# Transformer block on eight cores: rotation in three pieces, requests set some steps behind their input, first loads in the order of need

## The diff under test

- "rope" becomes three events: `rope_cos` (VectorE, in place in `raw`) at tick + 4, `rope_sin` (GpSimd, in place in `swp`) at tick + 5, the sum at tick + 8. The temporary `rt` goes, `raw` and `swp` have 5 buffers each for 4. Q, K, N and B units have deadlines 4 steps earlier.
- The root of the bound (`n_root`) is an event two ticks behind B. The norm's mean, root, normalization and GpSimd's part have ticks 1, 2, 4, 5 (before: 1, 1, 3, 3). Stores of w1, x2, x2t and of the attention output stand later in the list.
- b2 is added in place in `ybuf` and x2 is stored from there; so the next residual load no longer waits for the store and is asked for at tick + 2 (before + 6), while the residual add waits for the store of two tiles before.
- In the first feed-forward block a step counts 3 ticks (before 2), T becomes ready 8 ticks behind W (before 7), and the last W units are released 18 steps behind their last step (before 10).
- At the start only one x block, the first Q and K weights, V weights and a quarter of the tables are loaded ahead; the other loads follow behind the first N and B units, and the first four V units move into the loop.

```diff
...
@@ -40,7 +40,7 @@
     out = []
     for P in range(NSEQ * NPAIR):
         for b in range(NBLK):
-            due, rel = first_step(P, b) - 9, (P - 1) * PER
+            due, rel = first_step(P, b) - 13, (P - 1) * PER
             if P == 7:
                 due = 6 * PER + 7 + 6 * b
             if P == 0:
...
@@ -59,13 +59,13 @@
                 if (s, h) == (1, 1):
                     due, rel = min(due, 10 * PER + 20 + 3 * t), 8 * PER + 32
                 if s == 0 and h == 0 and t < 4:
-                    due = -1
+                    due = 1
                 out.append((due, rel, ("V", s, h, t)))
     for q in range(4):
         out.append((76 + 64 * q, 72 + 64 * q, ("A", q)))
     for n in range(NSEQ * NT):
         s, t = n // NT, n % NT
-        at = 8 * PER + 16 + 16 * t if s == 0 else last_step(15, t // 4) + 10
+        at = 8 * PER + 16 + 16 * t if s == 0 else last_step(15, t // 4) + 18
         due = at + 8 if s == 0 else 700 + 4 * t
         out += [(due, at, ("W", s, t, 0)), (due + 8 - 7 * s, at, ("W", s, t, 1)),
                 (due + 20 - 17 * s, at, ("T", s, t, 0)), (due + 22 - 18 * s, at, ("T", s, t, 1))]
...
@@ -94,7 +94,9 @@
         if kind in "QK":
             plan.append(("qk_evict", u))
             plan.append(("swap", u))
-            at(tick + 5, ("rope", u))
+            at(tick + 4, ("rope_cos", u))
+            at(tick + 5, ("rope_sin", u))
+            at(tick + 8, ("rope", u))
             if kind == "K" and u[2] == 3 and u[1] + 2 < NSEQ * NPAIR:
                 at(tick + 1, ("wqk_load", u[1] + 2))
             if kind == "K" and u[1] == 7:
...
@@ -106,6 +108,7 @@
             plan.append(("n_reduce", u))
         elif kind == "B":
             plan.append(("n_bound", u))
+            at(tick + 2, ("n_root", u))
         elif kind == "V":
             plan.append(("v_evict", u))
             if u[3] == NT - 1 and u[1:3] != (1, 1):
...
@@ -115,28 +118,31 @@
             if u[1] < 3:
                 i = 8 * u[1] + 8
                 at(max(tick + 1, 16 + 8 * i), ("w1_prep", i))
-                at(max(tick + 5, 20 + 8 * i), ("w1_store", i))
+                at(max(tick + 8, 24 + 8 * i), ("w1_store", i))
         elif kind == "W":
             plan.append(("w_add", u))
             if u[3] == 1:
                 n = u[1] * NT + u[2]
                 at(tick + 1, ("ln_mean", u))
-                at(tick + 3, ("ln_norm", u))
+                at(tick + 2, ("ln_root", u))
+                at(tick + 4, ("ln_norm", u))
+                at(tick + 5, ("ln_out", u))
+                at(tick + 9, ("ln_store", u))
                 if n + 2 < NSEQ * NT:
-                    at(tick + 6, ("xres_load", n + 2))
+                    at(tick + 2, ("xres_load", n + 2))
                 if u[1:3] == (0, 15):
-                    at(max(tick + 1, last_step(15, 0) + 8), ("aw_load", 1, 0))
-                    at(max(tick + 1, last_step(15, 1) + 8), ("aw_load", 1, 1))
+                    at(max(tick + 1, last_step(15, 0) + 14), ("aw_load", 1, 0))
+                    at(max(tick + 1, last_step(15, 1) + 14), ("aw_load", 1, 1))
                 if u[1:3] in ((1, 3), (1, 7)):
                     Ts = 2 + u[2] // 4
-                    at(max(tick + 1, last_step(15, Ts) + 8), ("aw_load", 1, Ts))
+                    at(max(tick + 1, last_step(15, Ts) + 14), ("aw_load", 1, Ts))
                 if u[1:3] == (1, 15):
                     for q in range(4, 8):
                         at(tick + 1, ("bw2_load", q))
         elif kind == "T":
             plan.append(("t_evict", u))
             if u[3] == 1:
-                at(tick + 2, ("t_store", u))
+                at(tick + 4, ("t_store", u))
         elif kind == "Z":
             plan.append(("z_evict", u))
             if u[1] == 1:
...
@@ -157,7 +163,7 @@
         if u[0] == "W" and m >= 2:
             return ("T", (m - 2) // NT, (m - 2) % NT, 1) in ended
         if u[0] == "T":
-            return ended.get(("W", u[1], u[2], 1), n) <= n - 7
+            return ended.get(("W", u[1], u[2], 1), n) <= n - 8
         return True
 
     def whole(u, tick):
...
@@ -170,23 +176,21 @@
     plan.append(("x_load", 0, 0))
     plan.append(("wqk_load", 0))
     plan.append(("wv_load", 0, 0))
-    for b in range(1, NBLK):
-        plan.append(("x_load", 0, b))
-    plan.append(("wqk_load", 1))
     for u in (("Q", 0, 0), ("K", 0, 0)):
         whole(u, 0)
-    for t in range(2):
-        whole(("V", 0, 0, t), 0)
+    plan.append(("x_load", 0, 1))
     whole(("N", 0, 0), 0)
-    whole(("V", 0, 0, 2), 0)
-    flush(6)
-    whole(("V", 0, 0, 3), 0)
+    flush(8)
     whole(("B", 0, 0), 0)
+    flush(2)
+    plan.append(("x_load", 0, 2))
+    plan.append(("x_load", 0, 3))
+    plan.append(("wqk_load", 1))
     for i in range(NFC):
         at(12 + 8 * i, ("w1_load", i))
         if i % 8 or i == 0:
             at(16 + 8 * i, ("w1_prep", i))
-            at(20 + 8 * i, ("w1_store", i))
+            at(24 + 8 * i, ("w1_store", i))
         n = 12 * PER + 4 + 19 * i // 4
         at(n, ("w2_load", i))
         at(n + 6, ("w2_prep", i))
...
@@ -236,7 +240,7 @@
                         if u not in ended:
                             forced.add(u)
                             whole(u, n)
-                want = [("rope", ("Q", P, Ts)), ("rope", ("K", P, Ts))]
+                want = [("rope", ("Q", P, Ts)), ("rope", ("K", P, Ts)), ("n_root", ("B", P, Ts))]
                 while any(w in [x[2] for x in later] for w in want):
                     plan.append(later.pop(0)[2])
             plan.append(("score", n))
...
@@ -263,7 +267,8 @@
                 plan.append(("pv", n - 2))
             if n - 2 == last_step(P, Ts):
                 plan.append(("group", P, Ts))
-                at(n + 4, ("group_out", P, Ts))
+                at(n + 5, ("group_out", P, Ts))
+                at(n + 8, ("group_store", P, Ts))
     if open_unit:
         emit_fill(NST + 2, unit_mms(open_unit) - i_mm)
     tick = NST + 4
...
@@ -279,11 +284,11 @@
         for fc in range(NFC):
             plan.append(("f1", u, fc))
             if u == 0:
-                tick += 2
+                tick += 3
                 flush(tick)
                 emit_fill(tick, 12)
         while u == 0 and (order or open_unit):
-            tick += 2
+            tick += 3
             flush(tick)
             emit_fill(tick, 12)
         flush(10 ** 9)
...
@@ -365,9 +370,8 @@
     vbuf = [area(49152 + 24576 * h, 24576) for h in range(2)]
     q_fm = [area(98304 + 8192 * i, 4096) for i in range(2)]
     k_fm = [area(98304 + 8192 * i + 4096, 4096) for i in range(2)]
-    raw = [area(114688 + 1024 * i, 1024) for i in range(4)]
-    swp = [area(118784 + 1024 * i, 1024) for i in range(4)]
-    rt = [area(122880 + 1024 * i, 1024) for i in range(2)]
+    raw = [area(114688 + 1024 * i, 1024) for i in range(5)]
+    swp = [area(119808 + 1024 * i, 1024) for i in range(5)]
     sqb = [area(124928 + 1024 * i, 1024) for i in range(2)] + [
         area(206848 + 1024 * i, 1024) for i in range(2)]
     pt = [area(126976 + 2048 * i, 2048) for i in range(NPT)]
...
@@ -461,9 +465,8 @@
     def sync_prog(e):
         for dst, src in ((ident, identd), (sel, seld), (sel4, sel4d), (maskt, masktd), (b1s, b1r)):
             e.dma_start(out=dst, in_=src).then_inc(SEM["c_small"], 16)
-        for i, c in enumerate((slice(0, 512), slice(512, S))):
-            e.dma_start(out=cosb[:, c], in_=cosd[:, c]).then_inc(SEM["c_cos%d" % i], 16)
-            e.dma_start(out=sinb[:, c], in_=sind[:, c]).then_inc(SEM["c_sin%d" % i], 16)
+        e.dma_start(out=cosb[:, 0:512], in_=cosd[:, 0:512]).then_inc(SEM["c_cos0"], 16)
+        e.dma_start(out=sinb[:, 0:512], in_=sind[:, 0:512]).then_inc(SEM["c_sin0"], 16)
         for ev in plan:
             what = ev[0]
             if what == "swap":
...
@@ -471,12 +474,15 @@
                 if i == 8:
                     e.dma_start(out=b2s, in_=b2b).then_inc(SEM["c_b2"], 16)
                 e.wait_ge(SEM["raw_ev"], i + 1)
-                if i >= 4:
-                    e.wait_ge(SEM["rope_sin"], i - 3)
+                if i == 2:
+                    e.dma_start(out=cosb[:, 512:S], in_=cosd[:, 512:S]).then_inc(SEM["c_cos1"], 16)
+                    e.dma_start(out=sinb[:, 512:S], in_=sind[:, 512:S]).then_inc(SEM["c_sin1"], 16)
+                if i >= 5:
+                    e.wait_ge(SEM["rope"], i - 4)
                 for to, frm in ((0, 32), (32, 0), (64, 96), (96, 64)):
-                    e.dma_start(out=swp[i % 4][to:to + 32, :], in_=raw[i % 4][frm:frm + 32, :]
-                                ).then_inc(SEM["swap%d" % (i % 4)], 16)
-            elif what == "group_out":
+                    e.dma_start(out=swp[i % 5][to:to + 32, :], in_=raw[i % 5][frm:frm + 32, :]
+                                ).then_inc(SEM["swap%d" % (i % 5)], 16)
+            elif what == "group_store":
                 g = ev[1] * NBLK + ev[2]
                 P, Ts = ev[1], ev[2]
```

(60 more changed lines are left out.)

## The computation

```python
Q, K, V = split_heads(x @ Wq.T), split_heads(x @ Wk.T), split_heads(x @ Wv.T)
Q, K = rope(Q), rope(K)              # t * cos + swap_halves(t) * sin
attn = softmax(mask(Q @ K.T / 8)) @ V
x = layernorm(x + attn @ Wo.T)
bw1, bw2 = alpha * sign(w1), alpha * sign(w2)   # alpha: row mean of |w|
x = layernorm(x + gelu(x @ bw1.T + b1) @ bw2.T + b2)
```

## The kernel as it stood

| | |
|---|---|
| time, median of 3 | 2468.51 us (2463.2 to 2589.99) |
| the profiled execution | 2461.9 us, span 2460.4 us |
| cores | 2446.4 to 2460.4 us |
| busy share PE, ACT, DVE, POOL | 83%, 41%, 37%, 28% |
| granted clock of TensorE, mean | 0.917 to 0.920 |

### Its profile

The page is one execution under the profiler, slowest core; times in us unless marked ns, Lnnn a source line. Parts: engine busy times, 40 slices in busy tenths (PEclk is TensorE's granted clock), DMA queues, the critical chain, the costliest instruction groups (busy, mean ns, idle before and its releaser), DMA issues.

```text
span 2460.4 us, 33589 instructions; the slowest of 8 cores (2446.4 to 2460.4 us)
## 1 busy us (share of the span) xinstructions
PE 2051.2 (83%) x9732; PEld 825.3 (34%) x9732; DVE 911.0 (37%) x1412; ACT 1018.0 (41%) x1186; POOL 692.4 (28%) x725
## 2 busy tenths in 40 slices
PE   3887987776888789975777576689999999999998
PEld 1222332222332233321222133334444444444443
DVE  2365556555434544554555342221203020211203
ACT  0455765674655466663555442203040312213040
POOL 2244334335324433454656342210000000000000
PEclk8888989898898899987888788889999999999999
DMA  7132232225234221243434583351111120111101
GB/s 127 55 92 79 70 97 74 75 86 128 47 56 106 65 84 43 83 126 116 129 108 137 170 269 130 103 179 52 43 44 51 36 86 18 69 35 52 43 26 52
DMA packets 104223, 211.48 MB, mean 86 GB/s; under 512 B 15728, under 2 KB 48752, under 8 KB 102384
## 3 DMA queue, kind: packets, MB, share of 16 engines
q1 hardware_dynamic: 97568, 186.27, 23.4%
q0 software_dynamic: 6480, 23.07, 5.8%
HBM read 148.46 MB, written 67.11 MB: 88 GB/s over the span
## 4 chain that ended last, share of the span: by engine, by line
PE 62%; DVE 10%; issue 9%; DMA 7%; POOL 7%; SPq 3%; DVEq 1%; ACT 1%; POOLq 0%; ACTq 0%
PE psS L817 17%; PE psP L840 9%; PE psF L840 9%; PE psP L801 7%; PE psF L719 6%; PE psS L779 5%; PE psF L727 4%; DMA AR<-AR 3%; PE psF L755 3%; POOL AR L642 3%; DVE AR L935 2%; PE psS L785 2%; SPq L477 1%; POOL AR L689 1%; DVE AR L1006 1%
## 5 line engine op out<-in xcount | busy, mean ns | idle before, releaser
L862 ACT ACTIVATE AR<-psS,cols 128x1024 bf16<-128x1024 f32 (+3 forms) x640 | 619.1, 984 | 497.1 <-PE psS L785 251.2
L912 ACT ACTIVATE AR<-psS,b1s,a 128x512 bf16<-128x512 f32 x256 | 199.2, 778 | 673.8 <-PE psS L817 673.8
L817 PE MATMUL psS<-AR 128*128 128x512 bf16 x2048 | 455.6, 384 | 0.0
L719 PE MATMUL psF<-AR 128*128 128x512 bf16 x1024 | 307.0, 414 | 124.3 <-DVEq L937 69.5
L801 PE MATMUL psP<-AR 128*128 128x512 bf16 (+3 forms) x1280 | 367.5, 380 | 22.7 <-DVE AR L1006 21.2
L817 PEld LDWEIGHTS psS<-AR 128*128 128x128 bf16 x2048 | 202.3, 99 | 246.3 <-issue 10.2
L779 PE MATMUL psS<-AR 64*128 64x512 bf16 (+3 forms) x1280 | 245.5, 380 | 36.1 <-DVE AR L952 25.3
L632 POOL TENSOR_TENSOR AR<-AR 128x512 bf16<-128x512 bf16 x128 | 134.6, 1052 | 371.9 <-DVE AR L935 354.4
L694 POOL TENSOR_SCALAR cols<-cols 128x1 f32<-128x1 f32 x32 | 7.0, 220 | 804.6 <-DVE cols L1108 804.6
L840 PE MATMUL psP<-AR 128*128 128x512 bf16 x1024 | 224.9, 380 | 0.0
L840 PE MATMUL psF<-AR 128*128 128x512 bf16 x1024 | 223.6, 379 | 0.0
(11 more groups left out here) (71 smaller groups left out, 1706.9 us busy)
## 6 DMA issues: line engine op xcount, KB each, us to landing
AR<-AR SPq DMA_DIRECT2D x512, 32.0 KB, 1.9
AR<-w1p SPq DMA_DIRECT2D x32, 512.0 KB, 4.0
AR<-xs SPq DMA_DIRECT2D x32, 512.0 KB, 4.5
x_d<-AR SPq DMA_DIRECT2D x32, 512.0 KB, 2.9
AR<-w2p SPq DMA_DIRECT2D x32, 512.0 KB, 4.7
AR<-x_d SPq DMA_DIRECT2D x32, 512.0 KB, 4.2
y<-AR SPq DMA_DIRECT2D x32, 512.0 KB, 2.9
AR<-xp POOLq DMA_DIRECT2D x8, 1024.0 KB, 11.0
```

The costliest lines, as they stand in the source:

```text
L719: mm = e.matmul(ps, wqk[P % 2][kind == "K"][:, i * 128:(i + 1) * 128], x_fm[b][:, i * 512:(i + 1) * 512], start=(i == 0), stop=last)
L817: mm = e.matmul(psS[:, (fc % 4) * 512:(fc % 4 + 1) * 512], bw1[fc // 8][:, dc, (fc % 8) * 128:(fc % 8 + 1) * 128], src[:, :, dc, :], start ...
L862: e.activation(pt[n % NPT].rearrange("p (e q) -> p e q", q=512)[:, :, c0:512], psS[:, o:o + 1024].rearrange("p (e q) -> p e q", q=512)[:, ...
L912: e.activation(h_fm[fc], psS[:, (fc % 4) * 512:(fc % 4 + 1) * 512], AF.Gelu, bias=b1s[:, fc:fc + 1], scale=a1[:, fc:fc + 1]).then_inc(SEM[ ...
```

## Timing with the edit

The kernel now needs 5.3% less time.

The changed kernel takes 2338.2 us (median of 4; lowest 2325.2), a ratio of 0.9465 to the kernel before, 95% interval 0.9388 to 0.9541. The kernel before, run again beside the experiments, has a median of 2466.4 us. In some executions the cores of one die show a lower granted clock and the time is some 100 to 240 us longer; the comparisons leave these out.

What follows compares the result with a forecast made beforehand. No engine was taken as full before the last 840 us: in-order queues leave TensorE 359 us of gaps. Gains of 8 + 50 + 45, less about 10, make 93 us, from 2468.5 to 2375 us, range 2310 to 2440.

Steps and rivals of the forecast that it cites:

- Start: First loads: swap back in some 5 us instead of 23.3, less some 12 us for later V matmuls; net about 8 us.
- Rotation and root: Middle, 60 to 1620 us: asking later for the rotation's sum and the bound's root saves about half the waits, 50 us.
- two named waits: TensorE waiting for banks in the middle: 69.5 us behind the eviction of Q and K, 29.0 behind the bound.
- Output stage: Residual add: 77 us of bank waits and 58.4 us for its load; other store buffer and earlier load save 45 us.
- usually over: Output stage: the residual add gains a wait for the older store, which has usually ended by then; no size given.
- Given back: Part of the savings returns as other waits, since matmuls still need their banks; about 10 us taken off the sum.
- Clock: TensorE: denser work should keep or raise the granted clock, 0.88 from 60 to 1620 us; no time counted for it.
- The way to the other side: Residual add waiting for a late store, and filling work forced earlier, bring new gaps: about 2480 us; chance of slower 0.04.
- The rival that looked strong: Follow-up theory: SyncE's queue no longer stands at stores; putting them back should lose 50 us or more; no chance given.

## Looking back

### Why the prediction was right, and where its terms were off

**Main cause.** The kernel gained 128 us (2466 to 2338) above all because VectorE no longer stands in its queue at the rotation's sum, waiting for GpSimd's sine product. With the three pieces of the rotation asked for together again and all else left changed, the kernel took 2422.8 us, 85 us more, and VectorE's wait for the product was 114.0 us instead of 7.8. With the rotation alone changed (ticks, products in place, fifth buffer), the kernel before went from 2466.7 to 2400.5 us and the wait from 170.6 to 6.4 us.

**The range held, and the mechanism was right.** The prediction was 2375 us (2310 to 2440), 93 us of gain. It named the queues that wait in order, and VectorE at the sum, as what holds up TensorE's banks. It counted 8 us at the start, 50 for the rotation and the root, 45 for the output stage, less 10 given back. Each term against the chip:

- *Start, 8 us net.* The lead was there, but nearly all of it was lost again. The first exponential came at 41 instead of 56 us, and the first swap in 9.5 instead of 23.3 us (5 were expected, from "half the tables" moved behind it; it was three quarters of them). The 21st exponential came at 117 us in both kernels, with 12 more matmuls of filling work done, an estimate of 5 us at 0.38 us each; the 41st came at 158 instead of 155 us, with 9 more done (3 us). So 5 us at most are left of the 8, and hardly any by the 41st step. Beside the V matmuls, which the prediction counted, TensorE now waits 7.2 us for an x block that is loaded later. With the rotation put back and all else changed, start too, the 161st exponential came at 397 us, as in the old kernel. The start was not tried by itself.
- *Rotation and root, 50 us.* This is the term that was mis-sized: it took half of TensorE's two named waits (69.5 us behind the eviction of Q and K, 29.0 behind the bound). The rotation is worth 66 us alone in the old kernel and 85 in the new one. The two named waits did fall by 48 us on the slowest cores (98.5 to 50.7), just as forecast, but they are not where the time was: with the rotation put back they came back by 10 only (to 60.5), while the kernel lost 85. Two things were missing. First, a VectorE that stands delays everything behind it, so the cost also lay in waits under other names: with the rotation put back, TensorE's waits for the residual add's bank rose from 9.6 to 25.3 us and from 6.8 to 19.7 us. Second, the last 160 attention steps were not looked at by themselves. GpSimd adds up the w2 magnitudes there, 31 adds of 2.35 us, and the sine product stands behind them in its queue: of the 153.6 us that VectorE waited between 60 and 1620 us, 79.2 fell between 1041 and 1437, which are these steps. With the rotation put back and these adds cut to 8 columns (a part of w2's scale left out) the kernel took 2381.2 instead of 2422.8 us, and the stretch 339 instead of 382. From the old kernel to the new this stretch went from 394 to 332 us, nearly half of the gain.
- *Output stage, 45 us* (x2 stored from the other buffer, the residual load asked for earlier, the norm in more pieces). Alone in the old kernel it gave 26 us (2440.3); put back in the new kernel it cost about 55 (2391.8 and 2394.4). The 45 lies between, and no run shows it as such. The prediction said that the residual add's new wait for the older store "is usually over". It is, but not at the start of the feed-forward: there the add stood 24.3 us for a store and TensorE 22.5 us, in the stretch from 1349 to 1374 us, where the DMA engines were 93% busy, above all with the feed-forward's weights. This took the place of a wait of 20.0 us for the residual load, so this one stall was not removed but changed its name.
- *Given back, 10 us.* Nothing was given back on balance. Rotation and output stage alone give 66 and 26 us; the whole is 128. Part of the other 36 us belongs to the start, the root of the bound, the earlier deadlines and the stores: the new kernel without its rotation places is still 44 us faster than the old one, 18 more than the output stage alone gives, and without its output stage some 73 us faster, 7 more than the rotation alone. The rest, 18 to 29 us, is interplay: once one reason for VectorE's queue to stand is gone, removing the other is worth more. That reading is argued from the sums; the start, the root, the deadlines and the fifth buffer were not tried one by one.
- *Clock, "keep or raise", priced at nothing.* TensorE did the same 9732 matmuls in 2017.0 us of busy time instead of 2051.2 on the slowest cores. On the six cores of each kernel whose trace has all 9732 it was 2044 to 2054 us before and 2017 to 2026 after. Busy time weighted with the granted clock sums to 1920 to 1922 us before and 1922 to 1924 after, so the clock accounts for the whole difference of some 30 us. It is contained in what the other terms gave and does not come on top. The granted clock rose where gaps closed: in the last 160 steps TensorE was 68% busy at 0.82 before (first line) and 76% at 0.88 after (last line):

```profile
1035.00:1429.00 394.00, 269.69 (x1269) 93.42 (x1268) 198.37 (x306) 211.81 (x239) 217.96 (x180) 0.82 0.43 134
...
992.00:1324.00 332.00, 252.17 (x1242) 88.44 (x1239) 205.75 (x292) 210.81 (x239) 214.76 (x172) 0.88 0.51 158
```

  The Trainium skill, page "TensorE: Matmul & The Clock Gate", Part 1, has it that "the default state is throttled, and activity releases the throttle"; the two stretches agree with it.

**The way to the other side** was a late store plus earlier deadlines bringing gaps of the old size, 2480 us. A wait for a store did bring one gap of 22.5 us. It did not come from asking for the store late: with the stores' places put back a gap of 22.1 us stood there too.

**What was luck.** That the two named waits fell by the 50 us that were counted confirms little, since the time came mostly from elsewhere. The start's 8 us, which hardly showed, hid a part of what the rotation's term lacked (16 to 35 us). The range, 130 us wide, held the 37 us that were left.

**The rival that looked strong.** SyncE's queue stood 245.2 us at the attention store and 269.1 us at the x2 store in the old kernel, with the rotation's swaps behind. With all the stores' places put back it stood 365 us there instead of 192, and the kernel took 2345.7 us, 7.5 more, inside the interval of the new kernel's own time. A queue that stands is a cost only if what is behind it is ready.

### What to carry to other kernels

Where one program order feeds several in-order queues, look for the instruction that needs another engine's fresh result, and ask for it some steps behind that result, if need be with a buffer more: two changed ticks were worth 85 us in the new kernel, and 66 us in the old one together with a fifth buffer. Price such a wait in the engine that everybody else waits for, stage by stage, by all that stands behind it and not by the rows of TensorE that bear its name; half of the named waits, 50 us, was 16 to 35 us too low here. Before freeing a queue, ask whether its next item was ready: 173 us less of SyncE standing at stores (365 to 192) were worth less than 10.

### What the runs showed of the hardware

- VectorE and GpSimd slow each other when they work at once. VectorE's cosine product (two bf16 inputs of 128x512 in SBUF) took 692 ns in the mean before and 804 ns after, its sum 535 and 608 ns, and GpSimd's sine product 1215 and 1280 ns:

```profile
L947 DVE TENSOR_TENSOR AR<-AR 128x512 bf16<-128x512 bf16 x128 | 102.6, 804 | 57.0 <-DMA AR<-AR 45.6
```

```profile
L945 DVE TENSOR_TENSOR AR<-AR 128x512 bf16<-128x512 bf16 x128 | 88.6, 692 | 14.5 <-DVE AR L935 5.6 <-DVE cols L984 3.7 <-DVE AR L995 2.6
```

  Over 128 instructions the cosine product alone is 14 us more of VectorE (102.6 - 88.6). The single instructions of all eight cores show that meeting the other engine is what costs. In both kernels a cosine product beside an idle GpSimd took 418 ns, at most 427; one that GpSimd overlapped for more than half of its time took 925 ns in the mean before and 1015 after. The sum took 421 to 425 ns beside an idle GpSimd, and of 1024 sums 152 met GpSimd at work before and 619 after. The sine product took 1152 ns with no two-input VectorE operation beside it and 1339 (before) and 1328 ns (after) with one, and such a meeting befell 400 of 1024 before and 744 after. The Trainium skill, page "SBUF — State Buffer", section "SBUF: two separate sides", says that a VectorE operation with two SBUF inputs and a GpSimd operation that reads SBUF take their shared port as a lock, one after the other. These durations agree with it.
- A 32 KB swap lands in 1.9 us in the median, but took 23.3 us behind all first loads and 9.5 us behind fewer of them. A 512 KB store of x2 lands in 2.9 us in the median, but took 23.1 us while the DMA engines were 93% busy; the residual add waited for it, and TensorE for the add, so that TensorE did 7.5 us of work in 25 us:

```profile
1349.00:1374.00 25.00, 7.51 (x35) 3.23 (x33) 0.74 (x2) 2.33 (x3) 0.00 (x0) 0.72 0.93 288
```
